# Gather groups of two tiles instead of four in a graph layer, with half of each turn's group sums moved behind the turn on PE and ahead of the other work on DVE

## What was changed

GT goes from 4 to 2 and GR from 8 to 16, so the ring holds 32 tiles as before. The other sizes follow: GE = 256, GS = 4 groups in a turn of 8 tiles, NS = 113 turns, 904 tiles, NG = 452 groups. S_END and the places of the batches stay. On PE the first two groups of a turn are summed where all were, and the other two behind `turn(s + 2)`. On DVE the first two groups are added right behind `values(s + 2)`, the other two behind `shifts(s + 2)`, where the second group was.

```diff
-    GT = 4
+    GT = 2
     GE = GT * P
-    GR = 8
+    GR = 16
...
                 if 0 <= s < NS:
-                    for g in range(GS * s, GS * (s + 1)):
+                    for g in range(GS * s, GS * s + GS // 2):
                         total(g)
                 if s - 2 in A_AT:
                     denominators(A_AT[s - 2])
...
                 if s + 2 < NS:
                     turn(s + 2)
+                if 0 <= s < NS:
+                    for g in range(GS * s + GS // 2, GS * (s + 1)):
+                        total(g)
                 if s - 1 in K_AT:
                     key_sums(K_AT[s - 1])
...
                 if s + 2 < NS:
                     values(s + 2)
+                if 0 <= s < NS:
+                    for g in range(GS * s, GS * s + GS // 2):
+                        add_up(g)
+                        window_end(g)
                 if s - 1 in K_AT:
                     keys_one(K_AT[s - 1])
...
                 if s in FIRST:
                     logits_copied(FIRST[s])
-                if 0 <= s < NS:
-                    for g in range(GS * s, GS * s + GS // 2):
-                        add_up(g)
-                        window_end(g)
                 if s + 2 < NS:
                     shifts(s + 2)
```

## The computation

```python
    Wh = x @ W_w + W_b
    e = leaky(f_dst_part[col] + f_row_part[row] + a_b[0])
    ex = jnp.exp(e - m[row])
    denom = jax.ops.segment_sum(ex, row, num_segments=N)
    h_prime = jax.ops.segment_sum((ex / denom[row])[:, None] * Wh[col], row, num_segments=N)
...
    xn = _layernorm(x, axis=-1)
    x = x + relu(h_prime) + mix(xn)
    x = x + moe(_layernorm(x, axis=-1))
```

## Where the time went without the edit

| | |
|---|---|
| timed runs | 2489.85 us median of 3 (2477.82 to 2491.67) |
| profiled execution | 2489.72 us, span 2488.0 us, so 1.72 us lie around the span |
| busy, of the span | PE 76%, PE weight loads 55%, DVE 66%, ACT 38%, POOL 43% |
| granted PE clock, mean | 0.85 |
| gathers | 1000, 983 ns each on POOL |

### Profiler output for the unedited kernel

One profiled execution on the slowest core, in us unless ns is written; L12 is line 12 of the kernel. 1 busy time (PEld: TensorE's weight loads), 2 busy tenths in 40 slices (PEclk: granted clock), 3 DMA queues, 4 the chain that ended last, 5 costly groups with the idle time before them and its releaser, 6 DMA issues.

```text
span 2488.0 us, 40579 instructions
## 1 busy us (share of the span) xinstructions
PE 1891.6 (76%) x14164; PEld 1370.2 (55%) x14164; DVE 1642.6 (66%) x4169; ACT 947.4 (38%) x2134; POOL 1061.0 (43%) x1092
## 2 busy tenths in 40 slices
PE   4788985714767766888885687878787887789998
PEld 2657561613556544666663455555565655556666
DVE  5889796824656565665666576676776766676665
ACT  6312130201222212222222354545555554556664
POOL 2000005055666666555656555555555554530000
PEclk9989795857888877888886788988888888889999
DMA  5011120123545434343433333333333335750000
GB/s 155 12 46 65 39 72 11 65 83 106 159 136 144 131 97 100 98 101 98 102 87 90 76 75 84 77 79 76 84 75 89 81 80 73 75 62 10 10 12 18
DMA packets 126403, 194.85 MB, mean 78 GB/s; under 512 B 23155, under 2 KB 93795, under 8 KB 126179
## 3 DMA queue, kind: packets, MB, share of 16 engines
q0 software_dynamic: 50176, 132.74, 24.6%
q1 hardware_dynamic: 76005, 59.35, 7.6%
HBM read 165.16 MB, written 26.68 MB: 77 GB/s over the span
## 4 chain that ended last, share of the span: by engine, by line
PE 42%; DVE 26%; issue 14%; another core or an unknown queue 11%; ACT 3%; POOL 1%; DVEq 1%; DMA 1%; ACTq 0%; SPq 0%; POOLq 0%
PE bank L1197 8%; PE bank L1213 7%; PE bank L1063 3%; PE bank L1065 3%; PE bank L1064 3%; DVE big L1455 3%; DVE mloc L1538 3%; DVE big L1460 2%; PE bank L928 2%; PE bank L1031 2%; DVE big L1457 2%; DVE big L1462 2%; DVE work L1533 2%; DVE work L1516 1%
## 5 line engine op out<-in xcount | busy, mean ns | idle before, releaser
L631 POOL DMA_INDIRECT work<-table,tiles x1000 | 983.0, 983 | 713.3 <-PE bank L1065 391.6
L1063 PE MATMUL bank<-work,scr 128*128 128x257 f16 x1000 | 336.5, 337 | 32.5 <-issue 32.3
L1065 PE MATMUL bank<-work,scr 128*128 128x257 f16 x1000 | 336.8, 337 | 25.1 <-issue 24.9
L1064 PE MATMUL bank<-work,scr 128*128 128x256 f16 x1000 | 336.9, 337 | 21.8 <-issue 21.6
L1213 PE MATMUL bank<-big 128*128 128x256 f16 x2352 | 311.0, 274 | 11.5 <-issue 11.4
L1197 PE MATMUL bank<-scr,big 128*128 128x512 f16 (+1 forms) x1248 | 273.5, 368 | 3.0 <-ACT big L838 3.0
L1213 PEld LDWEIGHTS bank<-big 128*128 128x128 f16 x2352 | 230.6, 98 | 44.9 <-issue 14.2
L1538 DVE TENSOR_REDUCE mloc<-bank 128x2 f32<-128x1024 f16 x125 | 152.8, 1223 | 118.5 <-remote 59.1
L954 PE MATMUL bank<-big 128*128 128x208 f16 x1568 | 174.7, 266 | 72.5 <-DVE big L1462 60.4
L1031 PE MATMUL bank<-identh,work 128*128 128x128 f16 x1000 | 87.7, 239 | 164.4 <-DVE work L1533 117.5
L1505 DVE TENSOR_TENSOR s<-bank,work 128x8 f32<-128x8 f32 x125 | 20.4, 163 | 288.2 <-remote 200.7
(11 more groups left out here) (337 smaller groups left out, 3531.4 us busy)
## 6 DMA issues: line engine op xcount, KB each, us to landing
work<-table,tiles POOLq DMA_INDIRECT x1000
scr<-normed_cols SPq DMA_DIRECT2D x98, 128.0 KB
table<-big SPq DMA_DIRECT2D x49, 129.0 KB, 2.1
normed_rows<-scr SPq DMA_DIRECT2D x49, 128.5 KB, 2.9
big<-normed_rows SPq DMA_DIRECT2D x49, 128.5 KB
normed_cols<-big SPq DMA_DIRECT2D x49, 128.0 KB, 2.8
xs<-in_x_dram SPq DMA_DIRECT2D x4, 1536.0 KB, 14.8
out_dram<-work SPq DMA_DIRECT2D x48, 128.0 KB
```

Source lines behind the costliest of these rows:

```text
L631: pool.indirect_dma_start(G[:, r, j, :], None, table, bass.IndirectOffsetOnAxis(ap=col[:, t:t + 1], axis=0)).then_inc(rows_in[r // GS], 16)
L1063: pe.matmul(of[:, 0:D + 1], hi, Gh[:, r, j, 0:D + 1], start=(j == 0), stop=False)
L1064: pe.matmul(of[:, 0:D], hi, Gh[:, r, j, D + 2:2 * D + 2], start=False, stop=False)
L1065: mm = pe.matmul(of[:, 0:D + 1], lo, Gh[:, r, j, 0:D + 1], start=False, stop=(j == GT - 1))
```

## On the chip

Run time went down by 6.0%.

The changed kernel took **2338.98 us**, median of 10 runs (2332.87 to 2346.94), the kernel before 2489.17 in the same comparison (10 runs, 2468.82 to 2502.52): a ratio of 0.940 with an interval of 0.937 to 0.943, 150 us less. The forecast was 2329.

A forecast was written before the change was run, and what follows sets the result against it. The prediction took a closed loop of PE's spread report, first sums, POOL's eight gathers and their landing as the bound. From 2489.7 us it took 100 + 45 + 15 = 160 us off, giving 2329 us, range 2190 to 2447.

The forecast's parts named there:

- Fewer turns: 113 turns instead of 125: 12 loops go from 14.3 to 6.0 us each, 100 us less.
- The first group half as long: POOL's restart needs 6 matmuls, not 12: 0.9 us in each of 50 loops with experts, 45 us less.
- the closed loop: Spread's report, first group's sums, eight gathers on POOL, landing, next report: 13.8 us against a mean turn of 14.3.
- that reading: Clock rule: with sums behind `up` at 2.4 GHz, PE alone would win about 1.3 us a loop, 64 us.
- The query pass: POOL's earlier restart in the 25 query-pass turns, 0.6 us each: 15 us less.
- The second half of the sums: Groups 3 and 4, behind `up` and the one-hots, release POOL's gathers 5 to 8 about when needed: cost 0.
- my second: Rival, no gain in the turn: second release 1 us late eats the first's win; 2390 us, chance 0.18.
- third rival: Slower: reports of groups 3 and 4 held, POOL stands after four gathers, 2.2 us a turn; 2594 us, chance 0.07.
- a sign of being wrong: A second wait of POOL inside a batch of 1 us or more, meaning slower or no gain.
- The key pass and plain turns: POOL's earlier restart gains 0 there, as in the plain turn the sums wait anyway.
- More additions on DVE, and their tests: Two more additions a turn, 1.0 to 1.1 us, lie beside the gathers: 0; exposed tests, estimated 22 us, left out.
- Held reports: PE's late reports wait for the last gather's landing; sign: spread's reader still starts 1.7 to 2.1 us after its end.

The follow-up runs named there:

- e5_turns: The changed kernel with 125 turns instead of 113, the 12 added ones holding only empty edges; 2417.1 us.
- e4_order: The changed kernel with the old sizes (groups of four tiles, 125 turns) but the new order on PE and DVE; 2419.5 us.
- e10_pe_only: The kernel before with PE's change of order alone: a turn's second group summed behind `turn`, DVE's order old; 2406.4 us.
- e6_six: The changed kernel leaving out the last two of each turn's eight gathers from the fifth turn on; 2225.6 us, one run.
- e3_dve: The changed kernel with all four groups summed on PE ahead of `up`; 2542.9 us, 1.040 of the kernel before.
- before_again: The kernel before, unchanged, profiled again beside the experiments; 2440.1 us, one run.
- after_again: The changed kernel itself, run again as the yardstick beside the experiments; 2331.6 us, 0.956 of the kernel before.
- e12_sums_first: The changed kernel with PE's second half of the sums ahead of `turn` instead of behind it; 2359.7 us.
- e11_turn_first: The kernel before with `turn` ahead of `up` on PE, sums and additions as before; 2455.3 us, 1.001 of the kernel before.
- e2_pe: The changed kernel with DVE's first two additions back at their old place, ahead of `shifts`; 2380.6 us.
- e8: The changed kernel with DVE's first two additions moved from behind `values` to behind `reciprocals`; 2330.5 us.
- e9: The changed kernel with DVE's first two additions moved from behind `values` to behind `split`; 2331.2 us.

## Looking back

### Why the forecast came out, and where its steps did not

The total was 10 us from the forecast, but two of its terms were off, by 19 us one way and 21 the other, and made up for each other. That the total came so near is luck.

- **Fewer turns, 100 us less**: 100.4 in the first pair of profiles. In the second it is 12 x (13.78 - 5.98) = 94. Shown by e5_turns.
- **The first group half as long, 45 us less**: 64.4 us came, and not for this reason. The step that failed is the one that lets the gain hang on the length of the first group, with "I stay with 45, as POOL's loop and not PE's work ends last". e4_order has most of the gain and e10_pe_only all of it with a first group of 12 matmuls. In the changed kernel e6_six takes 2.5 us of gathers out of a loop and gains 0.36, and e3_dve holds PE back 3.9 us and loses 3.2, so there PE's work is on the loop. For the kernel before no run takes gathers out; that PE's work ended last there as well is argued. I had proved the closed loop on four single turns, of which only one had experts, and my 4.4 us a turn that POOL idles are 4.4 a wait, 4.1 a turn.

  By the prediction's own loop, the mean of all turns with experts that start a batch (58 before, 46 after) in us; the report is the start of line 1505, now 1508:

| kernel | report to first gather | batch of eight | end of the last gather to next report | sum |
|---|---|---|---|---|
| before | 1.60 | 10.09 | 2.77 | 14.46 |
| changed | 0.29 | 10.99 | 1.78 | 13.06 |
| before_again | 1.19 | 10.11 | 2.59 | 13.89 |
| e10_pe_only | 0.52 | 10.91 | 1.37 | 12.81 |

  The restart fell by 1.3 us and not by 0.9, and in e10_pe_only it fell without a shorter group. The batch grew by 0.9, more than half of it in front of the fifth gather, where the prediction has 0 for the second release. The report comes 1.0 us sooner behind the batch, where the prediction expected no change. The last two, which it took as 0, cancel.

  What makes PE faster? Its busy time a turn, from the stretches with experts and gathers, fell from 685.65 / 60 = 11.43 to 506.83 / 48 = 10.56 us, 0.87 of the 1.34. Against before_again (11.11) after_again saves 0.76 of 0.89, e10_pe_only 0.77 of 1.03, e4_order 0.50 of 0.66 and e12_sums_first 0.51 of 0.48; in e11_turn_first it rises by 0.12, and the loop with it. Two do not fit, as PE waits for DVE in them: e2_pe (0.50 less, and a loop 0.14 longer) and e3_dve (0.32 more, and a loop 2.27 longer). The busy time fell because fewer matmuls ran at 1.2 GHz: from the mean durations, with 270 ns for a fast and 422 for a slow matmul, (361 - 270) / 152 = 60% of the sums were slow before and 11% after. At 24 sums a turn and 0.11 us more for a slow one that alone is 24 x 0.11 x 0.49 = 1.3 us, more than PE saved, since `up` gives some of it back (before, then changed):

```profile
L1197 PE MATMUL bank<-scr,big 128*128 128x512 f16 x720 | 167.6, 382 | 0.0
```

```profile
L1197 PE MATMUL bank<-scr,big 128*128 128x512 f16 x576 | 143.9, 400 | 2.7 <-issue 2.7
```

  The rest of the 1.34, 0.47 us, is less idle time of PE. Its stall at line 1049 of the spread, 91.9 us in 60 turns, became 23.3 in 48 (next fences), and waits for DVE ahead of `turn` (18.5 us) and `down` (33.5) took a part of this back:

```profile
L1049 PE MATMUL bank<-tiles,work 128*128 128x2 f16 x480 | 38.1, 165 | 91.9 <-issue 51.7 <-ACT work L753 37.2 <-DVE tiles L1547 2.7
```

```profile
L1049 PE MATMUL bank<-tiles,work 128*128 128x2 f16 x384 | 25.9, 164 | 23.3 <-ACT work L753 13.3 <-issue 9.8
```

  So that PE's order makes the gain is shown; that it does so by the clock fits these rows, but no run changes the clock alone. The Trainium skill (TensorE: Matmul & The Clock Gate, Why this matters for your kernels) warns of idle gaps between bursts of matmuls, which drop the clock for those that follow; the trace agrees for the sums behind PE's wait of 1.19 us, which took 0.42. It is not a drop at once: in the earlier trace rows the sum at 1817.17 took 0.27 right behind a stall, which the prediction overlooked, and only from 1818.05 on did the sums take 0.42. In the prediction that reading gave 64 us, and I set it aside; that 64.4 were measured is in part luck, as PE's busy time makes 0.87 x 48 = 42 of them.
- **The query pass, 15 us less**: 6 more in the first pair, 11 in the second. **The second half of the sums, 0**, is the term that failed here. I timed the second release with `up` between the two halves. In the query pass there is none: PE comes to `turn` early, waits for DVE, and the 12 sums behind it start cold. A turn of the changed kernel:

```profile
1165.42 1.04 PE L1031 MATMUL bank<-identh,work 128*128 128x128 f16 x8 [0.88 <-issue]
1165.88 0.95 POOL L631 DMA_INDIRECT work<-table,tiles  x1 [0.30 <-issue]
1166.25 0.42 PE L1063 MATMUL bank<-work,scr 128*128 128x257 f16 x1
1166.46 0.42 PE L1064 MATMUL bank<-work,scr 128*128 128x256 f16 x1
...
1168.10 0.94 POOL L631 DMA_INDIRECT work<-table,tiles  x1 [1.27 <-PE bank L1065]
...
1175.42 0.15 DVE L1508 TENSOR_TENSOR s<-bank,work 128x8 f32<-128x8 f32 x1
```

  POOL stands 1.27 us inside the batch. PE's waits for the values in front of `turn` rose from 16.2 us to the following in the query pass:

```profile
PE bank L1031 <- DVE work L1536: 40.8, 20, 5.8
```

  This is my second and my third rival (a second release that is late) at a small price. With experts it is late too, by 1 us or more in 16 of the 46 turns of the table above, which the prediction named as a sign of being wrong; there the earlier report pays for it. e10_pe_only, with PE's order alone, has the longer query turns as well (13.32).
- **The key pass and plain turns, 0**: plain turns kept their length (11.87 and 11.98; 11.75 and 11.82). The first 29 turns took 12.43 us against 12.29 in the first pair, and 12.74 against 12.13 in the second, 4 and 18 us.
- **More additions on DVE, and their tests, 0**: held as far as the runs go. e8 and e9 move them without effect, although DVE is busy 83% of a loop with experts; no run takes the tests out, so their price, which I left out, is not measured.
- **Held reports**: they stayed, and e6_six shows them as the bound of turns without experts. The distance behind the last gather was 1.3 us in the loop shown and under 1.7 in 32 of 46 turns with experts, not the 1.7 to 2.1 that I named as a sign. There are exceptions: in the turns of e10_pe_only without experts line 1508 starts at 1335.27 and 1344.50 while POOL has yet to start gathers of the batch ahead of it (at 1335.64 and 1345.49). In the Trainium skill (Perfetto Trace Analysis, DMA Instruction — SWDGE (GPSIMD)) a gather's end in the profile is when its descriptors are made and not when its data have moved; distances of 1.3 to 2.1 us fit that, but no row shows the landing itself.

How much the change brings differs with the kernel before, whose sums ran slower in the first profile: 150 us in the first comparison, 108 beside the experiments. The forecast of 160 us less was made from a profile of the former.

Three things stay open: what the clock alone is worth, why most of PE's reports come only behind the last gather, and an order that splits the sums only in loops with `up`, which was not tried. By the table it could give back at most the 9 us (first pair) or 28 us (second pair) that the change loses ahead of the experts.

### What to carry to other kernels

Prove a loop's bound in each kind of loop apart: shorten the suspected work by a known amount and see whether the loop follows (2.5 us less of gathers gave 1.8 us where they were the bound and 0.4 where they were not). Read where short matmuls stand: here a sum followed the one before after 0.11 us behind a long run of matmuls and after 0.22 behind a wait, and the same move that saved 1.3 us a turn where `up` stood ahead cost 0.2 to 0.4 where nothing did. When a wait disappears from one line, look for it on the next line of the same loop before calling it saved. And put the whole loop together from its parts: here two parts that were taken as unchanged moved by a microsecond each, and cancelled.

### What was unexpected in the hardware

The kernel before took 2489 us in the first comparison and 2440 to 2445 beside the experiments, each within a spread of about 1.4%, while the changed one took 2339 and 2332. The difference goes with the sums that ran at 1.2 GHz: 361 and 341 ns a matmul with experts. By the sum above that is 24 x 0.11 x 20 / 152 = 0.35 of the 0.56 us between the two loops. Why the same program has more slow sums in one profile than in the other, no run shows.
